# Quantised feed-forward taken chunk by chunk, with spare matmuls into an unread bank at four waits

## The diff under test

1. The second norm is no longer computed from data. For a normalised row the mean is 0 and the variance v/(v+eps), so both inverse roots come from the same v in one Newton run (`two_roots`), and GpSimd writes the twice normalised rows (`normed_twice`) and adds residual and bias to X (`residual`).
2. Transposes, norm sums and first product of chunk 0 (transposes and sums of chunk 1 too) move into the last steps of attention 1; the high half of the norm is written by ScalarE instead of VectorE.
3. The rest of quantised_mlp goes chunk by chunk: X is updated by one instruction per chunk, its statistics and masked roots follow, and queries 0 and 1 of attention 2 are normalised, transposed and projected between the products. The largest of the mask is taken at step 46 of attention 1; roots of chunks 2 and 3 for attention 2 are taken at its step 4.
4. `keep_awake` puts matmuls (128 x 128 by 512 columns, f16) into a bank that nobody reads: 8 before attentions 2 and 3, 8 and 10 around the last transposes before the fixed-point gate and up products, 10 before its down products.

```diff
-NORM_STEPS = (51, 53, 55, 57, 59)
+TWO_ROOTS_STEP = 51
+KEEP_STEP = 46
-FRONTED = (1, 3)
+FRONTED = (1, 2, 3)
...
+            def normed_twice(chunks):
+                for b in range(BC * chunks[0], BC * (chunks[-1] + 1)):
+                    pool.tensor_scalar(XN2[:, b, :], X[:, b, :], MV[:, b, 0:1], R12[:, 1, b:b + 1], ALU.subtract, ALU.mult
+                                       ).then_inc(xn_ready[8], 1)
+            def residual(c):
+                for b in range(BC * c, BC * (c + 1)):
+                    ins = pool.tensor_scalar(XN1[:, b, :], X[:, b, :], MV[:, b, 0:1], R12[:, 0, b:b + 1], ALU.subtract, ALU.mult)
+                order(ins)
+                xc, nc_ = (v[:, BC * c:BC * (c + 1), :] for v in (X, XN1))
+                order(pool.tensor_tensor(nc_, nc_, b2.rearrange("p (o d) -> p o d", o=1).to_broadcast((P, BC, P)), ALU.add))
+                pool.tensor_tensor(xc, xc, nc_, ALU.add).then_inc(x_pre, 1)
+            pool.wait_ge(roots, 1)
+            pool.wait_ge(xt_mm[2], NC)
+            normed_twice((0, 1))
+            residual(0)
+            residual(1)
+            pool.wait_ge(roots, 2)
+            normed_twice((2, 3))
+            residual(2)
+            residual(3)
...
+            def keep_awake(n, to):
+                for _ in range(n):
+                    pe.matmul(to[:], WAH[:, 0, :], WAH[:, 0:4, :], start=True, stop=True)
...
# TensorE, attention(L), ahead of the first scores
                 if L > 0:
                     pe.wait_ge(p_sum, query_job(L, 1) + 1)
+                if L in NEAR:
+                    keep_awake(8, bank[7])
...
# TensorE, last steps of attention 1
+                    if L == 1 and n in (66, 67):
+                        pe.wait_ge(max_done, 2 * UNITS)
+                        quantised_transposes(n - 66, bank[n - 66])
+                    if L == 1 and n == 76:
+                        pe.wait_ge(fc_ready, 2)
+                        pe.wait_ge(exp_done, 2 * UNITS)
+                        first(0)
...
             def quantised_mlp():
-                pe.wait_ge(x_done, 2 * NB)
-                norm_transposes(8, XN2, range(2))
-                pe.wait_ge(fc_ready, 2)
-                for c in range(NC):
...
-                    if c == 1:
-                        norm_transposes(8, XN2, range(2, NC))
-                    if c >= 1:
-                        second(c - 1)
-                second(NC - 1)
+                first(1)
+                pe.wait_ge(x_done, 2 * NB)
+                second(0)
+                block_transposes()
+                second(1)
+                pe.wait_ge(l2_cp, 2)
+                quantised_transposes(2, bank[7])
+                pe.wait_ge(l2_cp, 3)
+                quantised_transposes(3, bank[6])
+                first(2)
+                pe.wait_ge(h_sum, 3)
+                transposes(2, 0, bank[7])
+                second(2)
+                pe.wait_ge(h_sum, NC)
+                queries(2, 0, bank[6])
+                first(3)
+                transposes(2, 1, bank[7])
+                second(3)
+                pe.wait_ge(p_sum, query_job(2, 0) + 1)
+                queries(2, 1, bank[6])
...
             def fixed_point_mlp():
                 pe.wait_ge(exp_done, 3 * UNITS)
-                fixed_transposes(3, bank[3])
                 pe.wait_ge(oc_cp, 3 * NB)
                 pe.wait_ge(on_done, 3 * NB)
                 pe.wait_ge(x_done, 3 * NB)
+                keep_awake(8, bank[7])
+                fixed_transposes(3, bank[3])
+                keep_awake(10, bank[7])
...
+                pe.wait_ge(gm_part, 5)
+                pe.wait_ge(gu_cp, 24)
+                keep_awake(10, bank[6])
                 down(0)
...
# ScalarE, quantised_mlp
+                    if c == 1:
+                        for i in range(3):
+                            act.wait_ge(l2_tr, i + 1)
+                            m = 4 * i
+                            n = 4 if i < 2 else 1
+                            act.copy(WL2T[:, m:m + n, :].rearrange("p m o -> p (m o)"), bank[6 + i % 2][:, 0:P * n]
+                                     ).then_inc(l2_cp, 1)
+                        norm_sums(2, bank[7])
+                        norm_sums(3, bank[6])
+                    if c == 2:
+                        hi_part(4, 0, bank[7])
+                        query_sums(2, 0, bank[6])
+                hi_part(4, 1, bank[7])
+                query_sums(2, 1, bank[6])
...
# VectorE, quantised_mlp
-                for part in range(5):
-                    two_norms(NB // 2, NB, part)
...
+                two_roots(slice(2 * BC, NB))
+                update(0)
+                masked_root(slice(0, BC))
+                norm_lo(2)
+                query_norm(0)
+                norm_lo(3)
+                update(1)
+                lo_part(4, 0, bank[7])
+                masked_root(slice(BC, 2 * BC))
+                query_norm(1)
+                query_lo(2, 0)
+                update(2)
+                lo_part(4, 1, bank[7])
+                update(3)
+                query_lo(2, 1)
```

More of the change, by code:

```diff
@@ L257, in flamingo @@
         RT = sb("RT", [P, P])
-        MV2 = sb("MV2", [P, NB, 2])
+        R12 = sb("R12", [P, 2, NB])
         MKH = sb("MKH", [NB, 2, P], F16)
@@ L300, in flamingo @@
         WL2T = region(14336, 9 * P).rearrange("p (m o) -> p m o", m=9)
-        XNC = [region(18432 if L == 0 else 17408, 2 * CT).rearrange("p (s i d) -> p s i d", s=2, i=BC) for L in range(NL)]
+        XNC = [region((18432, 17408, 0, 17408)[L], 2 * CT).rearrange("p (s i d) -> p s i d", s=2, i=BC) for L in range(NL)]
         RQ = region(128, 128)
@@ L358, in flamingo @@
             sem(n) for n in ("fc_ready", "h_sum", "f1_mm", "silu_done", "f2_mm", "f2_out"))
-        gm_part, gm_all = sem("gm_part"), sem("gm_all")
+        gm_part, gm_all, x_pre, roots = sem("gm_part"), sem("gm_all"), sem("x_pre"), sem("roots")
         xi_done, gu_mm, gu_cp, gate_r, sig2, o_q, d_mm, d_out = (
@@ L597, in _ @@
             pool.tensor_tensor(w, w, scale, ALU.mult).then_inc(l2_deq, 1)
+            b2 = SMALL[:, 128:256]
+            order(pool.tensor_scalar(SCAL[:, 24:25], TG[:, 5:6], 0.5, None, ALU.mult))
+            order(pool.tensor_scalar(b2, ROWS[:, R_B2:R_B2 + P], SCAL[:, 24:25], 1.0, ALU.mult, ALU.mult))
+            def normed_twice(chunks):
[18 more added lines that the diff above has]
+            residual(3)
             def maxima_rows(L):
@@ L960, in experts, with quantised_transposes, first, block_transposes @@
                         queries(1, c - 1, bank[7])
-            def quantised_mlp():
-                pe.wait_ge(x_done, 2 * NB)
-                norm_transposes(8, XN2, range(2))
-                pe.wait_ge(fc_ready, 2)
-                for c in range(NC):
-                    pe.wait_ge(xt_lo[8], c + 1)
-                    for i in range(NI):
-                        if c >= 1:
[L971 to L975, removed]
-                    if c == 1:
-                        norm_transposes(8, XN2, range(2, NC))
-                    if c >= 1:
-                        second(c - 1)
-                second(NC - 1)
+            def quantised_transposes(c, to):
+                pe.wait_ge(xn_ready[8], BC * (c + 1))
+                for b in range(BC):
+                    mm = pe.transpose(to[:, P * b:P * (b + 1)], XN2[:, BC * c + b, :], ID[:])
+                mm.then_inc(xt_mm[8], 1)
+            def first(c):
+                pe.wait_ge(xt_lo[8], c + 1)
+                for i in range(NI):
+                    if c >= 1:
+                        pe.wait_ge(silu_done, 4 * (c - 1) + i + 1)
+                    elif i < 2:
+                        pe.wait_ge(h_sum, i + 1)
+                    w = FC1[:, P * i:P * (i + 1)]
+                    pe.matmul(bank[i][:], w, XTH[:, BC * c:BC * (c + 1), :], start=True, stop=False)
+                    pe.matmul(bank[i][:], w, XTL[:, BC * c:BC * (c + 1), :], start=False, stop=True
+                              ).then_inc(f1_mm, 1)
+            def block_transposes():
                 pe.wait_ge(l2_deq, 1)
@@ L989, in quantised_mlp @@
                         mm.then_inc(l2_tr, 1)
+            def quantised_mlp():
+                first(1)
[18 more added lines that the diff above has]
+                queries(2, 1, bank[6])
             def second(c):
                 pe.wait_ge(silu_done, 4 * (c + 1))
-                if c >= 2:
-                    pe.wait_ge(f2_out, 4 * (c - 1))
+                if c < 2:
+                    pe.wait_ge(oc_cp, 2 * NB)
+                else:
+                    pe.wait_ge(f2_out, c - 1)
                 for t in range(BC):
@@ L1198, in attention @@
                         hi_part(1, c, bank[c])
+                    if L == 1 and n in (67, 68):
+                        norm_sums(n - 67, bank[n - 67])
             def experts():
@@ L1236, in experts, with norm_sums @@
                         query_sums(1, c - 1, bank[7])
-            def quantised_mlp():
```

(66 more changed lines are left out.)

## What the kernel has to compute

```python
def _L1_ffn_ref(x, ln_gamma, ln_beta, fc1_q, fc1_scales, fc1_bias, fc2_q, fc2_scales, fc2_bias):
    residual = x
    mu = jnp.mean(x, axis=-1, keepdims=True)
    var = jnp.mean(jnp.square(x - mu), axis=-1, keepdims=True)
    h = (x - mu) * jax.lax.rsqrt(var + EPS) * ln_gamma + ln_beta
    w1 = _dequant(fc1_q, fc1_scales, G)
    y = jax.nn.silu(h.reshape(-1, H) @ w1 + fc1_bias)
    w2 = _dequant(fc2_q, fc2_scales, G)
    z = y @ w2 + fc2_bias
    return residual + 0.5 * z.reshape(residual.shape)

x = x + tanh(g_ffn[1]) * _L1_ffn_ref(_layernorm(x), ...)
x = x + tanh(g_xattn[2]) * _L2_xattn_ref(_layernorm(x), ctx, ctx, mask, Wq, Wk, Wv, Wo)
x = x + tanh(g_ffn[2]) * _L2_ffn_ref(_layernorm(x), w_gate, w_up, w_down)   # fixed point, global maxima
```

## Where the time went without the edit

| what | value |
| --- | --- |
| time, three runs | 894.06 us median, 894.03 to 896.59 |
| profiled execution | 891.96 us, span 889.8 us |
| TensorE matmul busy | 678.0 us (76%) |
| VectorE busy | 696.5 us (78%) |
| ScalarE busy | 523.3 us (59%) |
| GpSimd busy | 206.4 us (23%) |
| chain that ended last | TensorE 49%, VectorE 30%, issue 10%, ScalarE 6%, DMA 3% |
| mean granted TensorE clock | 0.909 of full |

### Profiler output for the unedited kernel

The page is one execution under the profiler, slowest core; times in us unless marked ns, Lnnn a source line. Parts: engine busy times, 40 slices in busy tenths (PEclk is TensorE's granted clock), DMA queues, the critical chain, the costliest instruction groups (busy, mean ns, idle before and its releaser), DMA issues.

```text
span 889.8 us, 22499 instructions
## 1 busy us (share of the span) xinstructions
PE 678.0 (76%) x8636; PEld 522.6 (59%) x8636; DVE 696.5 (78%) x1850; ACT 523.3 (59%) x931; POOL 206.4 (23%) x270
## 2 busy tenths in 40 slices
PE   0588897799999999799877855999959005588862
PEld 0366686567777777577765645888844005367641
DVE  6898777787797979887896865776587997777758
ACT  2355786799999999556545521665526212176641
POOL 3640286000000010005500003332310400344310
PEclk9999999899999999989998877999988556699995
DMA  6485320000000010043301002223010000223201
GB/s 232 136 259 159 96 62 12 15 1 1 2 2 21 12 31 14 12 136 94 85 17 25 1 1 72 75 75 85 18 25 1 0 0 0 72 57 75 45 3 47
DMA packets 90715, 46.19 MB, mean 52 GB/s; under 512 B 72809, under 2 KB 87570, under 8 KB 90226
## 3 DMA queue, kind: packets, MB, share of 16 engines
q1 hardware_dynamic: 83874, 38.22, 15.6%
q0 software_dynamic: 6736, 6.55, 2.5%
HBM read 30.80 MB, written 16.65 MB: 53 GB/s over the span
## 4 chain that ended last, share of the span: by engine, by line
PE 49%; DVE 30%; issue 10%; ACT 6%; DMA 3%; SPq 2%; POOL 0%; ACTq 0%; DVEq 0%; POOLq 0%
PE bank L632 6%; PE bank L633 6%; PE bank L634 6%; PE bank L770 5%; PE bank L687 4%; DVE NM L1529 4%; PE bank L756 4%; PE bank L817 2%; PE bank L1016 2%; PE bank L686 2%; PE bank L997 2%; PE bank L755 2%; PE bank L758 1%; PE bank L790 1%; DMA SQ<-qscr 1%
## 5 line engine op out<-in xcount | busy, mean ns | idle before, releaser
L1187 ACT ACTIVATE PR<-bank 128x512 f32<-128x512 f32 x256 | 151.4, 592 | 121.1 <-PE bank L758 66.1
L1529 DVE TENSOR_REDUCE NM<-bank 128x4 f32<-128x512 f32 x256 | 172.5, 677 | 33.0 <-PE bank L687 31.2
L687 PE MATMUL bank<-SK,SQ 128*128 128x128 f16 x1024 | 116.6, 230 | 25.6 <-DVE NM L1529 13.7
L756 PE MATMUL bank<-SQ,SK 128*128 128x128 f16 x1024 | 132.5, 221 | 0.5 <-ACT PR L1187 0.5
L133 DVE SCALAR_TENSOR_TENSOR REGION<-REGION,HS 128x512 f16<-128x512 f32 x144 | 104.2, 762 | 28.0 <-ACT REGION L1216 27.3
L1209 ACT ACTIVATE REGION<-bank,EXPERTS 128x512 f32<-128x512 f32 x144 | 108.4, 780 | 6.1 <-PE bank L634 5.3
L687 PEld LDWEIGHTS bank<-SK,SQ 128*128 128x128 f16 x1024 | 83.6, 104 | 47.7 <-DVE NM L1529 16.2
L632 PE MATMUL bank<-REGION 128*128 128x128 f16 x576 | 100.0, 221 | 4.2 <-DVE REGION L133 3.9
L1216 ACT ACTIVATE REGION<-REGION,EXPERTS 128x512 f16<-128x512 f32 x144 | 100.5, 727 | 0.0
L633 PE MATMUL bank<-REGION 128*128 128x128 f16 x576 | 99.9, 221 | 0.0
L634 PE MATMUL bank<-REGION 128*128 128x128 f16 x576 | 99.9, 221 | 0.0
(11 more groups left out here) (299 smaller groups left out, 1503.7 us busy)
## 6 DMA issues: line engine op xcount, KB each, us to landing
SK<-kscr SPq DMA_DIRECT2D x64, 128.0 KB, 2.6
SQ<-qscr SPq DMA_DIRECT2D x224, 32.0 KB, 2.3
kscr<-PJH SPq DMA_DIRECT2D x32, 128.0 KB, 2.1
qscr<-PJH SPq DMA_DIRECT2D x32, 128.0 KB, 2.1
REGION<-up_w_in SPq DMA_DIRECT2D x3, 768.0 KB, 6.0
REGION<-down_w_in SPq DMA_DIRECT2D x3, 768.0 KB, 6.2
kscr<-PJL SPq DMA_DIRECT2D x16, 128.0 KB, 2.2
qscr<-PJL SPq DMA_DIRECT2D x16, 128.0 KB, 2.1
```

Of the source, the lines that this page charges most:

```text
L687: mm = pe.matmul(dst[:, cols], SQ[:, slot, j, cols], SK[:, slot, cols], start=L != 2, stop=True)
L756: mm = pe.matmul(dst[:, cols], SK[:, slot, cols], SQ[:, slot, j, cols], start=L != 2, stop=L in NEAR)
L1187: act.activation(PR[:, m % 4, :], bank[2 + m % 2][:], ACT.Exp, scale=float(DK) ** -0.5).then_inc(exp_done, 1)
L1529: ins = dve.tensor_reduce(to, bank[n % 2][:].rearrange("p (g t) -> p g t", g=NG), AX.X, ALU.max, negate=True)
```

## On the chip

The edit saved 2.7% of the run time.

The changed kernel takes 869.37 us (median, 867.18 to 871.20) against 894.04 us before: a ratio of 0.9726 with a 95% interval of 0.9685 to 0.9767, 24.7 us less. Its profiled execution took 869.7 us, span 867.9 us, which is 21.9 us under the span of 889.8 us before. VectorE's busy time fell from 696.5 to 678.8 us, GpSimd's rose from 206.4 to 243.0 us, and TensorE's, the spare matmuls included, stayed (678.0 and 678.2 us): on TensorE the gain is waiting that went away.

What follows compares the result with a forecast made beforehand. The prediction took a serial 56.4 us stage between attentions 1 and 2 as the bound. Stage minus 25, attention 1 minus 2, attention 2 plus 1, spares minus 2, 1, 1, 1: minus 31, 863 us; predicted 864, range 855 to 874.

Steps and rivals of the forecast that it cites:

- The main cause of the gain: Behind the last second product: 22 us of update, norm, query projection and scratch round trip move between the products.
- the length of the reworked stage: From attention 1's last update of X to attention 2's first scores: 31 us instead of 56.4, minus 25.
- Attention 1: Attention 1 loses some 9 us of VectorE norms, gains 2 us of mask and a first product: minus 2.
- The spare matmuls: Full instead of half clock: minus 2 us ahead of attention 2, 1 and 1 at fixed-point products, 1 in attention 3.
- Attention 2: Attention 2 gets roots at its step 4: plus 1 us.
- The strongest way to the other side: Between the attentions: chunks serialise at half clock, stage again 56 us, 44 spares partly in the way; about 902 us; slower 0.03.

## Looking back

### Why the time fell by less than forecast, though inside the range

The forecast was 864 us (855 to 874), from a sum of minus 31 us; measured are 869.4 us, minus 24.7.

**The main cause of the gain** is the one that was named: the query work of attention 2 moved between the products of the feed-forward. The stretch from the end of the last second product to the first scores fell from 22.1 to 4.1 us, and with the queries alone put back behind the products the kernel took 885.6 us, 16.2 us more than the 869.4 us of the changed kernel. So that move carries about two thirds of the 24.7 us. The traces give the same share with less scatter: the stage between the two attentions took 56.9 us before, 38.3 us changed and 50.4 us with the queries put back, so 12.1 of its 18.5 us are this move's. The products themselves did not get shorter (34.7 and 34.3 us); with the queries put back they took 31.1 us. What the algebraic second norm and the early first product save there, together some 3.7 us, is spent on the query work between them; no run parts the two.

**The term that was mis-sized** is the length of the reworked stage. It was forecast at 31 us (minus 25) and is 38.3 us (minus 18.5; the 56.4 us that the forecast started from are counted from the end of the last update of X, the 56.9 us here from its start). The forecast added up the work of each engine, found none above 25 us, and gave 6 us for hand-overs. For VectorE that holds: an estimated 24 us, and it was busy 23.9 us. TensorE was put at some 23 us (14.3 of second products and 9 of the rest). It was busy 29.7 us and waited 8.6 us, which makes the 38.3. So the term that fell short is TensorE's work, by some 6 us; the waits were sized about right:

- TensorE's work is for the most part on the chain, so the stage grows with it. Each chunk's second product waits for the activation of its own first product and the next first product stands behind the second in program order, so the engines take turns. With half of the second product left out TensorE was busy 9.7 us less and the stage shrank by 7.4 us, to 30.9 us.
- The second products were taken at 3.58 us each (14.3 us). They took 4.08, 3.74, 3.84 and 5.47 us, together 17.1 us. The fourth began at a low clock; in the kernel with the queries put back, where it ran at 1.00, it took 3.84 us. The kernel before already needed 16.1 us for its four, 5.08 us for the first, while the forecast read the last two. The three first products had the low clock too, at chunk 1. These are windows of the changed kernel in the first product of chunk 1 and in the last second product (length, busy time of PE, PEld, DVE, ACT and POOL, then the granted clock):

```profile
485.40:488.00 2.60, 2.60 (x8) 1.04 (x8) 1.36 (x8) 2.60 (x5) 0.89 (x2) 0.50 0.02 6
512.00:515.00 3.00, 3.00 (x16) 3.00 (x17) 0.69 (x1) 0.38 (x1) 1.80 (x4) 0.59 0.17 48
```

- The eight spare matmuls ahead of attention 2 lie in the stage with 1.9 us. The forecast had no term for them there. Of waits, 31 us less 23 us of work left TensorE 8 us, and it waited 8.6 us (for ScalarE's activations 4.8, VectorE's low half 1.9, ScalarE's projection copy 1.6 and small ones).

**Attention 1** was forecast at minus 2 us and gave minus 0.6, which is less than the spread: its end lies between 482.9 and 485.0 us in the traces of the seven kernels. VectorE has less to do in it, but from 454 us on its chain of waits runs through TensorE's scores, value products, transposes and output products, which the change leaves as they are. And the largest of the mask with the comparison behind it, put at 2 us, takes 3.1 us on the chain (2.18 and 0.96 us, from 441.7 us; the comparison took 0.17 us in the kernel before).

**The spare matmuls** were forecast at minus 2 us ahead of attention 2, minus 1 ahead of attention 3 and minus 1 at each fixed-point place, 5 us in all. The total fits by luck, the places do not. Without all 44 the kernel took 874.6 us, 5.2 us more; with the 28 at the gate and down products alone it took 869.4 us, the same as with all. At those products the spares fill a wait right up to the product: the granted clock is 1.00 there instead of 0.50, and the stretches are 3.0 and 2.2 us shorter than before (2.7 and 1.9 us shorter than in the kernel without spares). The kernel before with the spares and nothing else took 890.4 us, 3.0 us less (1.8 to 4.6 by the interval), so they do not need the rest of the change. Ahead of attention 2 the clock was at 1.00 in any case, behind TensorE's unbroken work in the last second product (0.59 at 512 to 515 us, 1.00 from 517.4 us on), and the spares delayed the scores by 1.8 us. The forecast read the clock in the profile of the kernel before, where TensorE had waited 7.75 us ahead of the scores, and did not ask whether the change itself would take that wait away. Ahead of attention 3 nothing was gained either.

By the Trainium skill, "TensorE: Matmul & The Clock Gate", Part 1: The HAM clock gate, the clock has two states, 1.2 and 2.4 GHz. The traces agree: short windows mostly show 0.50 or 1.00, and by that rule 0.59 is a window in which it changed.

**Attention 2** was to get 1 us longer by the roots at its step 4 and got 1.1 us longer (118.4 to 119.5 us). All seven traces fit: 118.2 and 118.4 us with the roots ahead of it, 119.5 to 121.2 us with them inside. The chain of the changed kernel runs through these roots for 2.5 us, from 525.7 to 528.2 us. No run moved the roots alone, so this cause is the likely one and not shown.

**The strongest way to the other side** (the chunks serialise and the spares lie in the way, 902 us) was half true. The chunks do hand over serially, but four chunks in series with the query work inside cost 34.3 us, no more than the products alone before. A second product took at most 5.47 us, not 7.2. Of the spares, the eight ahead of attention 2 cost 1.8 us on the path; ahead of the gate product they cost nothing, as that stretch takes 7.8 to 7.9 us with and without them.

**What stays open:** from the first scores of attention 3 to the end it took between 121.7 and 125.4 us in the seven traces, with no change made inside that stretch. In every one of them the granted clock falls to 0.50 at the first scores or within some 5 us of them, and stays there for some 13 to 20 us. This spread is as large as the smaller effects here, so effects under 2 us are read from the stretches and not from the totals.

### What to carry to other kernels

When a stage ends with a tail of norm, projection and a trip through memory for only the first part of the next stage's input, run that tail chunk by chunk between the products; here it was worth 12 us in the stage itself and 16 of 894 us in the total. Estimate such a chunked stage along its chain (product, activation, product), with the clock that its products will get, and not by the busiest engine at its best: no engine was put above 25 us, the chain was 38. Spare matmuls pay where they fill a wait up to the very product that follows (5 us here for 28 of them); they give nothing where another wait follows, or where the work in front keeps the clock up.

### What the runs showed of the hardware beyond the forecast

Some short VectorE instructions were held until a GpSimd instruction ended. From the timeline of the changed kernel (start, length, engine, line, operation):

```profile
496.54 1.27 POOL L616 TENSOR_TENSOR REGION<-REGION,SMALL 128x512 f32<-128x512 f32 x1
496.57 1.26 DVE L1550 TENSOR_TENSOR RSTD<-RSTD,SMALL 128x4 f32<-128x4 f32 x1
...
504.83 1.27 POOL L617 TENSOR_TENSOR X<-X,REGION 128x512 f32<-128x512 f32 x1
...
505.02 1.12 DVE L1512 TENSOR_SCALAR RSTD<-RSTD 128x4 int32<-128x4 int32 x1
```

Elsewhere these two take 0.16 to 0.17 us; here both end with GpSimd's instruction. The comparison with the largest of the mask, a tensor_scalar too, took 0.94 us instead of 0.17 and ended at 444.8 us with a GpSimd instruction of 3.14 us. By the Trainium skill, "SBUF — State Buffer", Who interferes with whom, VectorE and GpSimd share one pair of ports as an exclusive lock, which one of them holds for a whole instruction. The first pair of lines, a VectorE instruction with two SBUF inputs, agrees with that. The second has one input; by the page such an instruction (a tensor_scalar) can enter a mode that uses both pairs of ports and is then held too. No run here shows which mode it was in.

GpSimd took 0.79 to 0.94 us (means of its two groups) for a 128 x 128 norm that VectorE does in 0.34 us. With half of the second product left out its work on the last two chunks ran for 18.5 us almost without a break, and the chain of waits lay on it.
